# Transposing the softmax probabilities of a causal attention by DMA instead of by TensorE

## What was changed

The 544 transposes of 128x128 blocks on TensorE and the 72 ScalarE copies of their results are gone. In their place SyncE's queue issues, for each pair, 8 (or 4) DMAs with `transpose=True`, each from one 128x128 bf16 block (32 KB) of `psb` to one of `ptb`. They wait for the exponentials of the pair and, from the third pair on, for the values of pair p-2; the values of pair p, and the exponentials of pair p+3, wait for the semaphore that the DMAs of pair p raise.

```diff
+        for p in range(NPAIR):                      # in sync_program
+            e.wait_ge(s["expd"], p + 1)
+            if p >= 2:
+                e.wait_ge(s["o_mm"], p - 1)
+            for q in range(4 * HALVES[p]):
+                e.dma_start(out=self.ptb[p % 2][:, q * 128:(q + 1) * 128],
+                            in_=self.psb[p % 3][:, q * 128:(q + 1) * 128],
+                            transpose=True).then_inc(s[f"pt_dma{p % 2}"], 16)
...
-    def transposes(self, e, p):
-        s = self.s
-        e.wait_ge(s["expd"], p + 1)
-        if p >= 2:
-            e.wait_ge(s["pt_ev"], p - 1)
-        for q in range(4 * HALVES[p]):
-            i = e.transpose(self.pst[2 + p % 2][:, q * 128:(q + 1) * 128],
-                            self.psb[p % 3][:, q * 128:(q + 1) * 128], self.idb[:])
-        i.then_inc(s["t_mm"], 1)
+    def wait_transposed(self, e, p):
+        e.wait_ge(self.s[f"pt_dma{p % 2}"], 16 * sum(4 * HALVES[q] for q in range(p % 2, p + 1, 2)))

     def values(self, e, p):
-        e.wait_ge(s["pt_ev"], p + 1)
+        self.wait_transposed(e, p)
...
         for k in range(NPAIR + 2):                  # in tensor_program
             if k < NPAIR:
                 self.scores(e, k)
-            if 1 <= k <= NPAIR:
-                self.transposes(e, k - 1)
             if k >= 2:
                 self.values(e, k - 2)
-        e.wait_ge(s["pt_ev"], NPAIR)
...
         for k in range(NPAIR + 3):                  # in scalar_program
-            if 1 <= k <= NPAIR:
-                p = k - 1
-                w = 512 * HALVES[p]
-                e.wait_ge(s["t_mm"], p + 1)
-                if p >= 2:
-                    e.wait_ge(s["o_mm"], p - 1)
-                e.copy(out=self.ptb[p % 2][:, 0:w], in_=self.pst[2 + p % 2][:, 0:w]).then_inc(s["pt_ev"], 1)
...
                 if k >= 3:
-                    e.wait_ge(s["t_mm"], k - 2)
+                    self.wait_transposed(e, k - 3)
```

More of the change, by code:

```diff
@@ L149, in __init__ @@
             "small eps cast_id ld0 ld1 ld2 ld3 ld4 ld5 ld6 ld7 q_mm q_ev_a q_ev_v "
-            "s_mm t_mm o_mm rmax negm alpha expd pt_ev acc lsum linv norm "
+            "s_mm o_mm rmax negm alpha expd pt_dma0 pt_dma1 acc lsum linv norm "
             "xq_ld0 xq_ld1 f_t f_pt f_mm f_y f_bn f_mv f_lnv f_rstd f_nb f_x1 xt_mm xt_ev stash x1_ld "
```

## The program it belongs to

```python
# x: (2, 8192, 1024)
kv = x @ W.T;  K, V = kv[..., :1024], kv[..., 1024:]
scores = einsum('bqd,bkd->bqk', x, K) + causal_mask
a = x + einsum('bqk,bkd->bqd', softmax(scores), V)
x = layernorm(x + a)
h = silu(tlin(x, w1)) * tlin(x, w2)          # 1024 -> 4096, ternary weights, a scale per output
h = gelu(tlin(h, h1));  h = gelu(tlin(h, h2))   # 4096 -> 4096
out = layernorm(x + tlin(h, w3))             # 4096 -> 1024
```

## The kernel as it stood

| | before |
|---|---|
| median of 3 runs | 3155.17 us |
| the profiled execution's own time | 3154.48 us |
| its span in the profile (slowest core) | 3152.9 us |
| spans of the 8 cores | 3146.5 to 3152.9 us |
| mean granted TensorE clock, by core | 0.992 to 0.994 of full speed |
| TensorE busy | 3076.5 us (98%) |
| ScalarE / VectorE busy | 487.7 us (15%) / 402.2 us (13%) |
| 16 DMA engines | GpSimd's queue 44.3%, SyncE's queue (q1) 0.3% of 16 engines' span |

### Profiler output for the unedited kernel

The page is one execution under the profiler, slowest core; times in us unless marked ns, Lnnn a source line. Parts: engine busy times, 40 slices in busy tenths (PEclk is TensorE's granted clock), DMA queues, the critical chain, the costliest instruction groups (busy, mean ns, idle before and its releaser), DMA issues.

```text
span 3152.9 us, 35001 instructions; the slowest of 8 cores (3146.5 to 3152.9 us)
## 1 busy us (share of the span) xinstructions
PE 3076.5 (98%) x14768; PEld 1413.7 (45%) x14768; DVE 402.2 (13%) x551; ACT 487.7 (15%) x607; POOL 230.3 (7%) x436
## 2 busy tenths in 40 slices
PE   7999999899999999999999999999999999999995
PEld 3444444444444444444444444444444444444442
DVE  1334334431100000000000023110000000000022
ACT  1333333451101010100101002110000101000001
POOL 2000001000000000000000000000000000000000
PEclk9999999999999999999999999999999999999998
DMA  9233345834444444444444545444444444444431
GB/s 161 36 54 54 46 63 82 166 107 75 79 74 79 75 76 78 74 80 74 77 77 75 106 71 123 78 76 75 79 74 79 75 76 78 74 80 74 77 64 54
DMA packets 70904, 250.52 MB, mean 79 GB/s; under 512 B 7520, under 2 KB 12000, under 8 KB 70496
## 3 DMA queue, kind: packets, MB, share of 16 engines
q0 software_dynamic: 65280, 226.52, 44.3%
q10 hardware_dynamic: 4752, 18.88, 1.7%
q1 hardware_dynamic: 720, 2.88, 0.3%
HBM read 464.26 MB, written 10.49 MB: 151 GB/s over the span
## 4 chain that ended last, share of the span: by engine, by line
PE 94%; DMA 3%; DVE 2%; issue 1%; ACT 0%; POOL 0%; ACTq 0%; DVEq 0%; POOLq 0%
PE ps L414 56%; PE ps L391 14%; PE ps L290 8%; PE ps L262 7%; PE ps L430 6%; DMA rxt<-xkt 2%; PE ps L359 1%; PE pst L275 1%; DMA wkb<-wk 1%; DVE z L527 1%; DMA xqt<-xqtok 1%; DVE z L530 1%; ACT z L578 0%; DVE stats L534 0%; PE pst L301 0%
## 5 line engine op out<-in xcount | busy, mean ns | idle before, releaser
L414 PE MATMUL ps<-afm,wb 128*128 128x512 bf16 x4096 | 884.4, 379 | 0.0
L414 PE MATMUL ps<-bfm,wb 128*128 128x512 bf16 x4096 | 884.4, 379 | 0.0
L414 PEld LDWEIGHTS ps<-afm,wb 128*128 128x128 bf16 x4096 | 400.8, 98 | 483.3
L414 PEld LDWEIGHTS ps<-bfm,wb 128*128 128x128 bf16 x4096 | 400.8, 98 | 483.3
L391 PE MATMUL ps<-x1fm,wb 128*128 128x512 bf16 x2048 | 446.0, 381 | 6.1 <-DVE z L527 3.6
L391 PEld LDWEIGHTS ps<-x1fm,wb 128*128 128x128 bf16 x2048 | 200.9, 98 | 250.5 <-issue 11.7
L527 DVE TENSOR_TENSOR z<-ps,s 128x512 f32<-128x512 f32 x32 | 21.5, 673 | 1948.6 <-PE ps L430 1948.6
L290 PE MATMUL ps<-rxk,ptb 128*128 128x512 bf16 x1088 | 248.3, 381 | 3.6 <-DVE oacc L474 3.6
L262 PE MATMUL ps<-rxt,qp 128*128 128x512 bf16 x1088 | 246.6, 379 | 1.2 <-DMA rxt<-xkt 1.2
L430 PE MATMUL ps<-wb,afm 128*128 128x512 bf16 x1024 | 224.0, 380 | 7.0 <-DVE z L527 7.0
L661 ACT ACTIVATE bfm<-ps,scl 128x1024 bf16<-128x1024 f32 x64 | 71.3, 1114 | 816.9 <-PE ps L414 816.9
(11 more groups left out here) (58 smaller groups left out, 783.9 us busy)
## 6 DMA issues: line engine op xcount, KB each, us to landing
wb<-h1t POOLq DMA_DIRECT2D x128, 512.0 KB, 5.1
wb<-h2t POOLq DMA_DIRECT2D x128, 512.0 KB, 5.1
wb<-wblk POOLq DMA_DIRECT2D x64, 512.0 KB, 5.1
rxt<-xkt POOLq DMA_DIRECT2D x32, 512.0 KB, 12.9
rxk<-xk POOLq DMA_DIRECT2D x32, 512.0 KB, 13.1
wb<-w3t POOLq DMA_DIRECT2D x32, 512.0 KB, 5.1
xqt<-xqtok ACTq DMA_DIRECT2D x16, 512.0 KB, 3.6
out<-z ACTq DMA_DIRECT2D x16, 512.0 KB, 2.7
```

What stands on the lines that cost most here:

```text
L414: i = e.matmul(ps[:, b * 512:(b + 1) * 512], wt[:, dl, c4 * 128:(c4 + 1) * 128], src[:, ch * 4 + dl, th * 512:(th + 1) * 512], start=(ch = ...
```

## On the chip

The edit cost 8.7% of the run time.

The changed kernel took 3429.97 us (median of eight, 3427.19 to 3434.07) against 3155.35 us: a ratio of 1.0873, with a 95% interval of 1.0861 to 1.0885. That is 275 us more. Executions in which the cores of one die had a lower granted clock than the others took longer; those of the changed kernel (3700.67 and 3941.76 us) and of the experiments are left out.

A forecast was written before the change was run, and what follows sets the result against it. TensorE bounds the attention before; after the change SyncE's DMA queue was to bound it: 544 x 1.3 = 707 us for a stretch of about 500 us, adding about 207 us to reach 3362 us, range 3118 to 3900 us.

The forecast's parts named there:

- What bounds the stage: Attention: a step without transposes lasts 6.9 us and needs 8 blocks, one every 0.86 us; above that the queue bounds.
- The price of a block: SyncE's queue, transposing DMAs in a row: 1.3 us each, the middle of a plain load's 0.387 us issue and 2.2 us landing.
- The reason given for a higher price: Transposing DMAs: a transpose writes in small pieces and should cost more than the issue of a plain copy, 0.387 us.
- the sum beside the price: Attention stretch: 544 x 1.3 = 707 us where it now takes about 500 us, so the time rises by about 207 us.
- The latency: Buffer of pair p-2: free when its values end, needed about 10.35 us later; a plain load lands in 2.2 us.
- The other side: Attention: blocks stream at under 0.86 us each, all DMAs hide, giving 3124 us; chance of faster by over 0.2%: 0.32.
- TensorE's 31 us: Attention on TensorE: transposes of 0.45 us leave each step, 0.056 us a block, 31 us for 544 blocks.
- The range: Whole kernel time: from 3118 us, all DMAs hidden, to 3900 us, each block waiting for about a whole landing.

## Looking back

### Why the prediction was right

**The main cause: each transposing DMA holds SyncE's instruction stream for 1.23 us, and 544 of them in a row are longer than the attention they should hide behind.** The 544 issues took 695.9 us, the short steps between them 27.2 us, and together with 50.4 us of waits they stretched the attention from 509 us to 784 us. The whole time rose from 3155.35 to 3429.97 us, and all of that lies in this stage: what follows it took 2566.9 us before and 2565.0 us after. With one DMA for the 4 or 8 blocks of a pair, 72 in all with the same bytes, the kernel took 3229 to 3245 us: some 190 of the 275 us were gone.

- **What bounds the stage.** The prediction said that a step without TensorE's transposes lasts 6.9 us, that eight blocks must come in that time, one every 0.86 us, and that at a higher price the queue becomes the bound and TensorE waits ahead of nearly all values. That is what happened: a block came every 1.28 us, an 8-block pair took 10.3 us, and TensorE stood idle 238.5 us ahead of the values for transposes that had not landed, in 52 waits for 72 pairs, where it had stood idle 1.3 us before.

- **The price of a block.** It was put at 1.3 us, the middle between the issue of a plain load (0.387 us) and its landing (2.2 us). It came out at 1.28 us of issue on average (695.9 / 544), 1.33 us with the steps between. The size was right; the middle of two bounds was luck rather than insight. The prediction said that the DMAs would hide if only issue counted, and took a plain load's issue for it. As it came out, nearly only issue counted, but that of a transposing DMA is three times as long. The reason given for a higher price, that a transpose writes in small pieces, was not the reason: with a quarter of the rows in each DMA the issue still took 1.227 us (3390.26 us for the kernel), and with 4 or 8 blocks in one DMA 1.218 us. The price is one of the instruction, hardly of the data. Moving the data was never near the bound: the queue's transfers took 3.5% of the 16 engines' span. The Trainium skill, "Advanced Engine Details and Errata", section "X-Bar Transpose (TRN2)", says that such transposes are as fast as regular DMAs. This trace agrees only in part: SyncE's queue, most of it transposes, took 3.5% of the engines' span for 20.78 MB, as much for a byte as GpSimd's loads, which also convert the type (39.4% for 226.52 MB), but twice as much as ScalarE's plain transfers (1.5% for 18.88 MB). The issue, where the time went, is not in that section.

- **The step that was mis-sized: the sum beside the price.** The prediction added 207 us, 544 x 1.3 = 707 us for a stretch of about 500. The measured rise is 275 us. The stretch was 509 us and is now 784: 723 us of issues with their steps, 50 us in which SyncE waited, and about 11 us at the two ends (the first scores and exponentials, the last landing and values). The sum had no term for the waits and the ends, 61 us of the 68 that it was short. As an estimate, 544 issues at the median of 1.232 us with the same steps and ends, no issue stretched and no wait, would have made 708 us of the stretch, 199 us more than before; the other 76 us are waits and issues that were stretched.

- **The latency.** The prediction gave a block 10.35 us of room and took a landing of 2.2 us from a plain load. The median landing was 2.4 us, but it reached 13.8 us behind loads of keys on the same 16 engines, and 28.6 us behind the weights of the next stage. Then TensorE waits, SyncE waits for TensorE to free the buffer, and the queue stops. With the loads of key blocks 2 to 7 cut from 512 to 16 KB each the kernel took 3389.45 us, 40 us less; so this is the smaller part of the rise. It grows where the issue is no longer the bound: with one DMA per pair the kernel took 3229 to 3245 us, and with the loads cut as well 3167.26 us.

- **The clock.** The prediction said nothing of it. While TensorE waited, the granted clock fell, to a mean of 0.88 over 100 to 550 us, against 1.00 before. Where the values follow a late landing on the chain, 16 matmuls took 5.0 to 6.5 us in place of 3.45; thirteen such pieces between 78 and 860 us come to about 29 us over that, presumably in part within SyncE's 50.4 us of waits. While the queue is the bound, slower matmuls should run in TensorE's idle time and cost nothing; no run isolated the clock.

- **The other side.** The way to a faster kernel was put at 3124 us: all DMAs hidden, TensorE's 31 us gained. The condition, under 0.86 us for a block, was missed by half. With one DMA for 8 blocks it holds more than five times over (1.218 us for a pair, against 6.9), and the kernel was still slower than before, by 71 to 89 us, since the landings then decide. With the loads of keys cut as well, scores and values ran back to back at 3.45 us each, without TensorE's transposes between them, but 35.8 us were lost to two late landings, one behind the opening loads (13.2 us) and one behind the weights of the next stage (22.6 us). That the gain of 31 us exists was seen in the steps; that it reaches the end was not shown by any run.

- **The range.** Its ends, 3118 and 3900 us, lie outside the prediction's own sums for all hidden (3124 us) and for a whole landing per block (3155 - 500 + 1197 = 3852 us). It held nearly every outcome, so that the time fell inside it says little; what was right is the direction, the bound and, by luck, the price.

### What to carry to other kernels

A DMA issued in a loop costs its queue the time of one issue, here about 1.23 us for a transposing one from 8 KB to 256 KB; multiply that by the count and set it against the step it should hide behind, before looking at bandwidth. Put as many blocks into one DMA as the operation takes: here 72 DMAs in place of 544 gave back some 190 of 275 us with the same bytes. The Trainium skill, "DMA: Bandwidth & Descriptors", section "Rules for kernel authors", says to combine small transfers, as under 64 KB it is mostly overhead; the runs agree: 32 KB and 256 KB took the same issue. And a small DMA that a stage waits for shares its engines with the bulk loads, so the latency to plan with is the one behind a load (up to 36 us here), not the median of 2.4 us.

### What was not expected of the hardware

- A DMA transpose of 32 rows x 128 columns, of 128 x 128, or of 128 x 1024 held SyncE for the same 1.22 to 1.23 us (medians 1.227, 1.232 and 1.217), three times the 0.387 us of the one plain 64 KB load looked at on the same queue.
- With the loads of keys cut, a transpose of 4 blocks landed 2.4 us after issue, as one of a single block did in the changed kernel (median), and one of 8 blocks after 3.1 us.
- Behind the weights loaded for the next stage a single issue was itself stretched, to 6.2 us for one block and 18.3 us for a pair, and the landing to 28.6 and 36.2 us.
- By the time that packets took, the transposes used about twice the DMA engines' time of ScalarE's plain transfers for a byte (3.5% of the span for the 20.78 MB of SyncE's queue, 1.5% for 18.88 MB).
